# Two of GpSimd's decay products and one of VectorE's output norms change their place in the head loop of a gated delta rule

**Profile.** The page is one execution under the profiler, slowest core; times in us unless marked ns, Lnnn a source line. Parts: engine busy times, 40 slices in busy tenths (PEclk is TensorE's granted clock), DMA queues, the critical chain, the costliest instruction groups (busy, mean ns, idle before and its releaser), DMA issues.

```text
span 1987.8 us, 43838 instructions
## 1 busy us (share of the span) xinstructions
PE 1781.4 (90%) x14798; PEld 1288.3 (65%) x14838; DVE 1404.9 (71%) x2477; ACT 990.9 (50%) x2744; POOL 703.9 (35%) x874
## 2 busy tenths in 40 slices
PE   4568886888879999999999999999999999999997
PEld 3236664333445567687687787777876877877776
DVE  5776774111258568878888888888788888888886
ACT  1002223777621236566565665565565656655654
POOL 5640002110040123362461542633624615526335
PEclk9779998999979999999999999999999999999999
DMA  6625664000012310110100101101101101001010
GB/s 251 220 86 172 193 185 125 20 23 11 1 63 71 94 62 2 43 43 0 43 37 6 43 0 43 43 0 43 43 0 43 37 6 43 4 38 43 0 64 21
DMA packets 76372, 112.40 MB, mean 57 GB/s; under 512 B 24332, under 2 KB 57756, under 8 KB 73122
## 3 DMA queue, kind: packets, MB, share of 16 engines
q1 hardware_dynamic: 72810, 102.95, 15.7%
q0 software_dynamic: 3072, 8.39, 1.3%
q10 hardware_dynamic: 446, 0.48, 0.1%
HBM read 86.22 MB, written 28.73 MB: 58 GB/s over the span
## 4 chain that ended last, share of the span: by engine, by line
PE 51%; POOL 7%; ACT 5%; DVE 5%; issue 4%; DMA 0%; ACTq 0%; DVEq 0%; POOLq 0%; SPq 0%
PE ps L1324 9%; PE ps L1381 4%; PE ps L1618 3%; PE ps L1515 3%; PE ps L1371 3%; POOL kq_decayed L1840 3%; PE ps L1605 3%; PE ps L1620 3%; PE ps L1589 3%; PE ps L1594 2%; ACT gmask_Q L1760 2%; PE ps L1555 2%; PE ps L1398 2%; PE ps L1408 2%; PE ps L1425 2%
## 5 line engine op out<-in xcount | busy, mean ns | idle before, releaser
L1840 POOL TENSOR_TENSOR kq_decayed<-conv,decay_rows 128x256 f32<-128x256 f32 x238 | 213.4, 918 | 459.3 <-PE ps L1618 459.3
L1968 DVE SCALAR_TENSOR_TENSOR conv<-raw,tap_st,conv 128x1024 f32<-128x1024 f32 x202 | 280.6, 1389 | 3.6
L1324 PE MATMUL ps<-xnT,w_conv_st 128*128 128x512 f32 x544 | 247.7, 599 | 0.2 <-issue 0.2
L817 DVE TENSOR_REDUCE m_part<-ps 128x1 f32<-128x640 f32 (+7 forms) x176 | 176.0, 1027 | 69.4 <-PE ps L668 48.9
L999 ACT ACTIVATE probs<-ps 128x1024 f32<-128x1024 f32 (+7 forms) x256 | 146.1, 661 | 57.5 <-PE ps L934 28.6
L1324 PEld LDWEIGHTS ps<-xnT,w_conv_st 128*128 128x128 f32 x544 | 98.9, 191 | 101.0 <-issue 96.5
L1381 PE MATMUL ps<-w_z_st,xnT 128*128 128x256 f32 x512 | 150.5, 396 | 0.0
L1639 ACT COPY raw<-ps 128x512 f32<-128x512 f32 x136 | 80.5, 592 | 125.4 <-PE ps L1324 124.6
L904 POOL DMA_INDIRECT slot_outputs<-scratch_slots_y,token_slots x32 | 30.3, 948 | 317.5 <-POOLq L497 208.7
L1371 PE MATMUL ps<-w_out_st,xn_nat 128*128 128x256 f32 x544 | 127.5, 388 | 8.2 <-ACT xn_nat L1672 8.2
L645 PE MATMUL ps<-k_stack,q_stack 128*128 128x512 bf16 (+3 forms) x360 | 95.5, 353 | 41.3 <-DVE m_part L817 20.6
(11 more groups left out here) (356 smaller groups left out, 4366.2 us busy)
## 6 DMA issues: line engine op xcount, KB each, us to landing
decay_rows<-scratch_egc SPq DMA_DIRECT2D x17, 1024.0 KB, 4.7
w_conv_st<-in_w_conv SPq DMA_DIRECT2D x17, 512.0 KB, 5.4
scratch_slots_x<-yacc SPq DMA_DIRECT2D x8, 1024.0 KB, 14.9
slot_rows<-scratch_slots_x SPq DMA_DIRECT2D x16, 512.0 KB, 5.0
scratch_slots_y<-slot_outputs SPq DMA_DIRECT2D x16, 512.0 KB, 4.0
w_gate_up<-in_gu SPq DMA_DIRECT2D x8, 768.0 KB
w_gate_up<-in_gu SPq DMA_DIRECT2D x32, 192.0 KB
k_nat_decayed<-in_gu SPq DMA_DIRECT2D x22, 256.0 KB, 2.8
```

What stands on the lines that cost most here:

```text
L817: dve.tensor_reduce(dst, src, AX.X, ALU.max).then_inc(s_max, 1)
L1324: mm = pe.matmul(ps[:, 6 + n % 2, :], wc[:, k, (n // 2) * P:(n // 2 + 1) * P], m.xnT[:, k, (n % 2) * HALF:(n % 2 + 1) * HALF], start=k == ...
L1840: op = g.tensor_tensor(kqe[:, e, :, at], cv[:, 0:2, at], egr[:, e, at].unsqueeze(1).broadcast_to([P, 2, P]), ALU.mult)
L1968: op = dve.scalar_tensor_tensor(out=cv[:, t, :], in0=raw[:, t, at:at + T], scalar=tap[:, t, at:at + 1], in1=cv[:, t, :], op0=ALU.mult, op1 ...
```

**Timings so far.**

| what | value |
|---|---|
| time, median of 3 (lowest to highest) | 1992.21 us (1988.84 to 1994.32) |
| profiled execution: its own time / its span | 1989.6 us / 1987.8 us |
| mean granted TensorE clock, whole span | 0.971 |
| busy: PE, DVE, ACT, POOL | 1781.4, 1404.9, 990.9, 703.9 us |
| one pass of the loop (last product L1620 to the same of the next) | 77.95 us |
| PE busy in 1341.20 to 1419.20 | 75.07 of 78.00 us |
| `kq_decayed` L1840 on the chain that ended last | 3% of the span |
| idle of PE before the last transposes of `o` (L1360, 1975.08) | 3.26 us |

**Computes.**

```python
def step(S, xs):
    qt, kt, vt, gt, bt = xs
    S = S * jnp.exp(gt)[..., None, None]
    kS = jnp.einsum('bhk,bhkv->bhv', kt, S)
    S = S + bt[..., None, None] * kt[..., :, None] * (vt - kS)[..., None, :]
    o = jnp.einsum('bhk,bhkv->bhv', qt, S)
    return (S, o)
...
var = jnp.mean(o * o, axis=-1, keepdims=True)
o = o * jax.lax.rsqrt(var + 1e-06) * norm_w * _silu(z)
return o.reshape(B, T, value_dim) @ W_out
```

**Patch.** GpSimd makes `kq_decayed` of chunks six and seven in the pass that uses it, behind its scaling of k (`ke`), and no longer at the end of the pass before; ahead of the loop only chunks one to five are made. VectorE's late output norm stands between its third and fourth pair of attention products instead of behind the fourth.

```diff
-            for c in range(1, NC):
+            for c in range(1, 6):
                 decayed(c)
             passed()
             with pool.Fori(0, NK) as i:
...
                     op.then_inc(s_ke, 1)
+                for c in (6, 7):
+                    decayed(c)
                 pool.wait_ge(s_conv, i * 4 + 4)
...
                 for c in range(1, NC):
-                    if c < NC - 1:
+                    if c < 6:
                         pool.wait_ge(s_su, i * 14 + 2 * c + 1)
-                    else:
-                        pool.wait_ge(s_aw, i * NC + NC)
-                    passed()
-                    decayed(c)
+                        passed()
+                        decayed(c)
                     if c == 5:
...
                     gate_z(c - 1)
                     if c == 4:
                         rsqrt_outputs(i, 0)
+                pool.wait_ge(s_aw, i * NC + NC)
                 gate_z(NC - 1)
                 rsqrt_outputs(i, 1)
                 totals(i + 1)
...
                     op.then_inc(s_u, 1)
-                gate_outputs(i, 1)
+                    if b == 2:
+                        gate_outputs(i, 1)
                 conv_op(i, 3, TAPS)
```

**Effect.** Slower: a run takes 0.69% more time than it did.

The changed kernel takes 2004.07 us (median of 10, 2001.51 to 2013.39) against 1991.51 us before (median of 10): 12.6 us more. The ratio of the runs' means is 1.0069, with a 95% interval of 1.0054 to 1.0084, which is 11 to 17 us. The kernel is slower, to which the forecast gave a chance of 0.07; faster or unchanged had 0.93.

What follows compares the result with a forecast made beforehand. In the loop over sixteen key heads the path runs from TensorE's last product through the late output norm to the next projections. 2.4 + 2.8 + 1.0 = 6.2 us off 1992.2 gives 1986.0 us, range 1980 to 1993 us.

Steps and rivals of the forecast that it cites:

- The moved operations land in GpSimd's idle time.: In the loop over key heads, the operations moved on GpSimd fill its idle time; no cost in the sum.
- The roots of the output variances, four operations earlier, near 1348.4.: GpSimd in the loop: four operations leave the string ahead of the norm, 2 x 1.4 = 2.8 us taken out.
- The projection of the outputs 0.15 us earlier in a head, 2.4 us in all.: TensorE in the loop: next projection starts at about 1354.6 instead of 1354.74, some 0.15 us a head, 2.4 us.
- Behind the loop 2.8 us, and a third of 3.1 us for a higher TensorE clock.: Behind the loop: all 2.8 us count; TensorE's idle stretch shrinks from 3.26 to some 0.5 us; clock counted at 1.0 us.
- The way to the slower side: In sixteen heads: roots half a microsecond late, VectorE waits, copies and projection slip 0.35 us; 1995 us; slower had 0.07.

**Why the prediction failed.**

The forecast was 1986.0 us, and the time is 2004.07 us. The main cause of the loss is a load that was not in the sum: SyncE, whose queue issues the transfers, issues the convolution's weights behind its wait for the seventh decayed product. The change makes that product complete 17.2 us instead of 7.0 us behind the last product of a head, the weights land in 5.4 us, and TensorE's first projection waits for them in 15 of the 16 passes (10.8 us by its own rows, 14.4 us by those of its weight loads). A pass grows from 77.99 to 79.01 us. With the change kept and these loads put ahead of the wait the kernel took 1987.1 us beside 1991.0 before; with nothing moved and only the loads made as late it took 2004.37 us.

Step by step:

- **"The moved operations land in GpSimd's idle time."** This is the step that failed. On GpSimd itself they cost nothing: its work behind the roots had moved up by 2.7 us, and its idle stretch behind them was 12.40 us instead of 12.56; and TensorE does not read the products until much later. But the term was put at nothing without asking who else waits for their count. It also releases SyncE's load of the decay rows, as the text ahead of the forecast says, and SyncE's instructions are worked off in order, so the weights, which do not depend on the products at all, wait with the decay rows. In the pass looked at in the kernel before, the load was issued at 1348.33, landed 5.4 us later at 1353.7 and was first read at 1363.09, a slack of 9.4 us. The change moved its issue by 10.2 us, counted from the last product of the head. The kernel's code shows the wait in the lines that issue the load, and the table of transfers gives the 5.4 us: 10.2 less 9.4 is a wait of 0.8 us a pass, most of the 1.02 us.
- **The roots of the output variances, four operations earlier, near 1348.4.** Right: in the changed kernel they end 7.9 us behind the last product of the head, which is 1348.4 on the clock of the trace before. The two gating products that moved up took over the hindrance by VectorE's convolution. The mean of GpSimd's gating product rose from 727 to 957 ns, that of the decay product fell from 918 to 800 ns, and both groups together went from 305.8 to 302.2 us. A product with a median of 0.73 us took up to 1.72 us beside the convolution: in the kernel before, the two of chunk six ended 0.6 us behind the end of one of VectorE's two convolution instructions each. The Trainium skill, SBUF — State Buffer, section "SBUF: two separate sides", describes the port pair that the two engines share as an exclusive lock, held for a whole instruction. The trace agrees: each of the two products seems to have got going only when a convolution instruction was over.
- **The projection of the outputs 0.15 us earlier in a head, 2.4 us in all.** The mechanism held, the size did not: the projection started 0.05 us earlier, and with the load out of the way a pass was 78.05 us against 77.99. This term is zero. The forecast had its reason right, that the norm ahead of the fourth pair makes ScalarE's four copies wait 1.2 us longer, but not what that means: the norm's new place gives away all that the moved products save. With the moved products, the norm left behind the fourth pair and the loads first, the kernel took 1965.7 us, and a pass was 76.73 us, 1.3 us under the pass before.
- **Behind the loop 2.8 us, and a third of 3.1 us for a higher TensorE clock.** TensorE's idle stretch shrank from 3.26 to 0.52 us as forecast. The granted clock in the last projection was 1.00 (the level of 2.4 GHz) instead of 0.55 (for the most part the level of 1.2 GHz), and its sixteen matmuls took 3.72 us instead of 6.73. Both parts add to 5.7 us, but the end came only 4.0 us earlier, because VectorE's eight mixing operations, which start at 1997.88 and end at 2003.27, then ran longer than the projection beside them (to 2000.10); the chain of waits runs on VectorE from the norm to the end. The 3.8 us of the sum agree with the 4.0 us by luck: the clock gave three times the 1.0 us counted for it, and VectorE, which was not in the sum, took 1.7 us back.
- **The way to the slower side** was given as late roots that delay VectorE's fourth pair of products, at 1995 us. The roots were in time, and the slower side was reached by the load.

The sum with the missing term: fifteen passes of 1.02 us less 4.0 us are 11.3 us, beside the 12.6 us measured (11 to 17 us).

**What to carry to other kernels.**

An operation moved to a later idle slot moves every semaphore that counts it: list all who wait for that count, the queue that issues the transfers first, and for each transfer behind the wait set its issue plus its landing time against its first reader. A load that does not depend on a wait belongs ahead of it in its queue; here its place decided between 2004.1 and 1987.1 us. And when work is put ahead of the last of a row of operations to spare one engine an idle stretch, ask what a third engine does with that last one: 1.2 us of idle TensorE only changed its place.

**What the runs showed of the hardware.**

The load of the convolution's weights, 512 KB, landed in 5.4 us (median) when it was issued 0.65 us behind the 1,024 KB of decay rows, and in 3.3 us when it was issued without them (both kernels with the weight loads first; their decay rows took 4.6 to 4.7 us as before). Two loads of 256 KB do the same: z's weights took 5.4 us behind the decay rows and 2.7 us without them, and the output weights 2.6 us alone in the kernel before and 5.6 us close behind the others in the changed one. Which part of the path the transfers share is not shown. The 2.1 us that the convolution's weights lose are more than the 0.7 to 1.0 us a pass that TensorE waited. The Trainium skill, SBUF — State Buffer, section "The DMA setup-cost knee", fits a transfer with 2 us and 436 GB/s; for 512 KB that is an estimate of 3.2 us. The 3.3 us of the load without neighbours agree with it.

Behind the loop TensorE runs two output projections of sixteen matmuls each. In the changed kernel it idled there for 1.62, 0.52 and 0.92 us between its groups, the granted clock was 1.00 (2.4 GHz), and the last projection took 3.72 us. In the kernel before, the middle one of these stretches was 3.26 us, and the last projection took 6.73 us at a clock of 0.55. This held in all six kernels: 3.72 us in the four with 0.5 us or less in the middle, 6.73 and 6.18 us in the two with 3.26 us. Short idle stretches did not always keep the clock up, though. In two of these four kernels (the changed one with the weight loads first, and the products moved with the norm left in its place) the first of the two projections, behind idle stretches of 0.52 and 1.62 us, took 5.34 and 5.31 us instead of 3.69, at a granted clock of 0.69 (between the levels of 1.2 and 2.4 GHz). The idle stretches ahead of it are the same in all six kernels, and why the clock fell in these two is open.
